# Layer norm by rows and a turn on TensorE for the first four batches, and a later place for the scaling of a bias row

**Profile.** The page is one execution under the profiler, slowest core; times in us unless marked ns, Lnnn a source line. Parts: engine busy times, 40 slices in busy tenths (PEclk is TensorE's granted clock), DMA queues, the critical chain, the costliest instruction groups (busy, mean ns, idle before and its releaser), DMA issues.

```text
span 1659.1 us, 29292 instructions
## 1 busy us (share of the span) xinstructions
PE 1604.2 (97%) x9032; PEld 1295.8 (78%) x9032; DVE 1039.1 (63%) x1893; ACT 761.2 (46%) x2649; POOL 762.4 (46%) x603
## 2 busy tenths in 40 slices
PE   6899999999999989999999999999987999999998
PEld 5688888888888767777777777777766878778777
DVE  7564356466564466666666666666677676676764
ACT  4312222122123567777777777777753333223332
POOL 4403113032030455555555555555557667666575
PEclk9899999999999999999999999999989999999999
DMA  9757758768697655555555555555652122122221
GB/s 318 216 160 187 236 167 235 244 197 241 209 234 219 170 158 154 153 153 154 154 152 155 155 155 154 156 155 156 176 172 77 70 83 101 51 101 78 73 101 51
DMA packets 207125, 262.57 MB, mean 158 GB/s; under 512 B 18305, under 2 KB 159233, under 8 KB 207074
## 3 DMA queue, kind: packets, MB, share of 16 engines
q1 hardware_dynamic: 207074, 261.91, 54.7%
HBM read 177.94 MB, written 83.91 MB: 158 GB/s over the span
## 4 chain that ended last, share of the span: by engine, by line
PE 77%; DVE 7%; POOL 7%; issue 6%; DMA 1%; ACT 1%; POOLq 0%; DVEq 0%; SPq 0%; ACTq 0%
PE bank L705 31%; PE bank L764 20%; PE bank L729 7%; PE bank L843 7%; PE bank L718 6%; PE bank L745 4%; POOL x L1626 3%; POOL a_full L1612 3%; DVE a_op_lo L1385 2%; DVE stats L1352 1%; PE bank L800 1%; DMA x_in<-in_x 1%; DVE parts L1394 1%; PE bank L859 1%; DMA cT_raw<-in_ctx 1%
## 5 line engine op out<-in xcount | busy, mean ns | idle before, releaser
L972 ACT ACTIVATE probs<-bank,neg_max 128x128 f32<-128x128 f32 x1024 | 362.8, 366 | 186.4 <-DVE neg_max L1269 186.4
L1559 POOL TENSOR_TENSOR probs<-probs,inv_sum 128x512 f32<-128x512 f32 x256 | 266.6, 1041 | 378.3 <-DVE inv_sum L1275 378.3
L1266 DVE TENSOR_REDUCE row_max<-bank 128x4 f32<-128x512 f32 x256 | 175.7, 687 | 111.0 <-PE bank L718 110.9
L705 PE MATMUL bank<-xT_hi,wq_hi 128*128 128x512 f32 x512 | 201.5, 394 | 10.7 <-issue 10.7
L972 ACT ACTIVATION_READ_ACCUMULATOR probs<-bank,neg_max 128x1 f32 x1024 | 207.8, 203 | 0.0
L1626 POOL TENSOR_TENSOR x<-x,parts 128x512 f32<-128x512 f32 x128 | 176.6, 1401 | 58.1 <-ACT parts L1055 52.1
L705 PE MATMUL bank<-xT_lo,wq_hi 128*128 128x512 f32 x512 | 200.3, 391 | 0.0
L705 PE MATMUL bank<-xT_hi,wq_lo 128*128 128x512 f32 x512 | 200.1, 391 | 0.0
L729 PEld LDWEIGHTS bank<-ident,probs 128*128 128x128 f32 x1024 | 120.6, 141 | 86.9 <-POOL probs L1559 33.3
L843 PE MATMUL bank<-w_op_hi,a_op_hi 128*128 128x512 f32 x448 | 180.7, 403 | 4.8 <-POOL w_op_lo L1532 3.7
L843 PE MATMUL bank<-w_op_lo,a_op_hi 128*128 128x512 f32 x448 | 175.8, 392 | 0.0
(11 more groups left out here) (121 smaller groups left out, 3479.1 us busy)
## 6 DMA issues: line engine op xcount, KB each, us to landing
q_stack<-queries SPq DMA_DIRECT2D x96, 512.0 KB, 6.6
cT_raw<-in_ctx SPq DMA_DIRECT2D x32, 512.0 KB, 6.3
x_nat<-in_x SPq DMA_DIRECT2D x32, 512.0 KB, 6.5
raw_x<-in_x_t SPq DMA_DIRECT2D x32, 512.0 KB, 6.2
queries<-ring_hi SPq DMA_DIRECT2D x64, 256.0 KB, 2.9
queries<-ring_lo SPq DMA_DIRECT2D x64, 256.0 KB, 3.7
x_in<-in_x SPq DMA_DIRECT2D x32, 512.0 KB, 8.8
attended<-x_out SPq DMA_DIRECT2D x32, 512.0 KB, 7.9
```

Source lines behind the costliest of these rows:

```text
L705: mm = nc.tensor.matmul(out, weights, data, start=(mm_of_group == 0), stop=(mm_of_group == GROUP_MM - 1))
L972: ins = nc.scalar.activation(m.probs[s % 4][:, j, :], m.score_ps[s % 2][:, j * P:(j + 1) * P], ACT.Exp, bias=m.neg_max[:, s, j:j + 1], sca ...
L1266: nc.vector.tensor_reduce(m.row_max[:, s, :], m.score_ps[s % 2][:, :].rearrange("p (g k) -> p g k", g=GROUPS), AX_X, ALU.max).then_inc(g.r ...
L1559: nc.gpsimd.tensor_tensor(m.probs[s % 4][:, :, :], m.probs[s % 4][:, :, :], m.inv_sum[:, s, :].unsqueeze(2).broadcast_to([P, GROUPS, P]), ...
```

**Old kernel.**

- median of 3 runs: 1661.11 us (1660.86 to 1661.49)
- the profiled execution's own time: 1660.98 us
- its span: 1659.1 us
- TensorE busy: 1604.2 us, 97% of the span
- VectorE busy: 1039.1 us, 63%
- ScalarE busy: 761.2 us, 46%
- GpSimd busy: 762.4 us, 46%
- TensorE on the chain that ended last: 77%
- load of `bo`, issue to landing: 10.0 us

**Task.**

```python
def _layernorm(x, axis=-1, eps=1e-05):
    m = jnp.mean(x, axis=axis, keepdims=True)
    v = jnp.var(x, axis=axis, keepdims=True)
    return (x - m) / jnp.sqrt(v + eps)

Q = _layernorm(x) @ Wq + bq
K = ctx @ Wk + bk
V = ctx @ Wv + bv
# 32 query heads of 32 columns, 8 key and value heads
w = softmax(Q K^T / sqrt(32))
y = (w V) @ Wo + bo
x = x + tanh(g_xattn[0]) * y
x = x + tanh(g_ffn[0]) * ffn(_layernorm(x))
```

**Modification.** For the first quad, x is no longer loaded transposed. Each batch is loaded by rows (as it was before, for the statistics), normed in place on VectorE in one operation, and turned on TensorE in eight 128 x 128 pieces into two banks of PSUM; ScalarE and VectorE take the high and low parts from there. The two K groups come behind two batches' turns each. The diagonals, the matrix of ones and their matmuls are gone. ScalarE splits the weights of Wq at other places in its order, and one low part of the context moves from GpSimd to VectorE. In attention batch 1 the scaling of `bo` moves from unit 3 to unit 5, GpSimd's two additions from units 4 and 6 to 6 and 7, and the first half of batch 0's output from unit 6 to 7.

```diff
@@ sync_program
-        if not i.at(0):
+        if not i.at(1) or b >= 2:
             need(sp, g.x_lo, i.n * QUAD + b - 1)
...
-        if not i.at(0):
+        if i.at(1) and b < 2:
+            sp.wait_ge(g.x_turned, 2 * b + 2)
+        elif not i.at(0):
             need(sp, g.stats_ready, (i.n * QUAD + b) * 2 - 2)
...
-    for b in range(QUAD):
-        load_xt(Step(0), b)
@@ tensor_program
+    def turn_first_x(b):
+        pe.wait_ge(g.xn_ready, b + 1)
+        if b >= 2:
+            pe.wait_ge(g.x_lo, b - 1)
+        for f in range(2):
+            for c in range(4):
+                k = 4 * f + c
+                mm = nc.tensor.transpose(m.first_x_ps[b % 2][f][:, c * P:(c + 1) * P], m.x_nat[b][:, k * P:(k + 1) * P], m.ident[:, :])
+            mm.then_inc(g.x_turned, 1)
...
-        elif i.at(0) and s == FIRST_K:
-            for half in range(2):
-                for b in (2 * half, 2 * half + 1):
-                    spread_moments(b)
-                project(i, s, half * GROUP_MM // 2, GROUP_MM // 2)
+        elif i.at(0) and s < FIRST_Q:
+            for b in (2 * (s - FIRST_K), 2 * (s - FIRST_K) + 1):
+                turn_first_x(b)
+            project(i, s, 0, GROUP_MM)
@@ scalar_program
+    def first_x_high(b):
+        act.wait_ge(g.x_turned, 2 * b + 2)
+        for turned, hi in first_x(m, b, 0):
+            ins = nc.scalar.activation(hi, turned, ACT.Copy)
+        ins.then_inc(g.x_hi, 1)
...
-            act.wait_ge(g.stats_ready, QUAD * 2)
+            act.wait_ge(g.x_turned, QUAD * 2)
...
-        if i.at(0) and s in (4, 5):
-            for w in (2 * s + 4, 2 * s + 5):
-                split_w(w)
...
-    x_high(Step(0), 0)
-    x_high(Step(0), 1)
-    split_w(8)
-    split_w(9)
-    x_high(Step(0), 2)
-    split_w(10)
-    x_high(Step(0), 3)
-    split_w(11)
+    for w in range(8, 12):
+        split_w(w)
+    first_x_high(0)
+    first_x_high(1)
+    split_w(12)
+    split_w(13)
+    first_x_high(2)
+    first_x_high(3)
+    split_w(14)
+    split_w(15)
@@ vector_program
+    def first_norm(b):
+        x = m.x_nat[b][:, :]
+        dve.wait_ge(g.rstd_ready, b + 1)
+        nc.vector.tensor_scalar(x, x, m.mean_var[b][:, 0:1], m.mean_var[b][:, 1:2],
+                                ALU.subtract, ALU.mult).then_inc(g.xn_ready, 1)
+
+    def first_x_low(b):
+        dve.wait_ge(g.x_hi, b + 1)
+        for (turned, lo), (_, hi) in zip(first_x(m, b, 1), first_x(m, b, 0)):
+            ins = nc.vector.tensor_tensor(lo, turned, hi, ALU.subtract)
+        ins.then_inc(g.x_lo, 1)
...
             if s == 6:
-                attended(a + (-1), 0)
+                if not a.at(1):
+                    attended(a + (-1), 0)
                 at_low(a, 0)
+            if a.at(1) and s == 7:
+                attended(Step(0), 0)
...
-                if s == 3:
+                if s == 5:
                     dve.wait_ge(g.gates_ready, 1)
                     dve.wait_ge(g.bo_loaded, DMA)
...
     split_w(2)
+    context_low(1)
     context_low(2)
...
-    dve.wait_ge(g.ident_ready, 1)
-    diagonals(0)
-    diagonals(1)
+    first_norm(0)
+    first_norm(1)
     row_stats(first, 3)
...
-    centre(first, 0)
-    scale(first, 0)
-    diagonals(2)
-    diagonals(3)
-    centre(first, 1)
-    scale(first, 1)
-    x_low(first, 0)
-    x_low(first, 1)
     split_w(8)
-    for b in (2, 3):
-        centre(first, b)
-        scale(first, b)
+    first_norm(2)
+    first_norm(3)
+    split_w(10)
+    first_x_low(0)
+    first_x_low(1)
     drain_low(first, 0)
     drain_low(first, 1)
-    split_w(10)
-    x_low(first, 2)
-    x_low(first, 3)
+    first_x_low(2)
+    first_x_low(3)
@@ gpsimd_program
-            if a.at(1) and s in (4, 6):
-                bias_x(Step(s // 2 - 2))
+            if a.at(1) and s >= 6:
+                bias_x(Step(s - 6))
...
-    for b in (1, 3):
-        context_low(Step(0), b)
+    context_low(Step(0), 3)
```

More of the change, by code:

```diff
@@ L169, in __init__ @@
         self.x_nat = [home(f"x_nat{i}", [P, EMBED], F32, at * KB) for i, at in enumerate((164, 168, 188, 192))]
-        self.raw_x = [home(f"raw_x{i}", [P, EMBED], F32, at * KB) for i, at in enumerate((32, 36, 156, 160))]
+        self.raw_x = [home(f"raw_x{i}", [P, EMBED], F32, at * KB) for i, at in enumerate((32, 36))]
         self.atT = [home(f"atT_{t}", [P, KC, P], F32R, (32 + 4 * i) * KB) for i, t in enumerate(("hi", "lo"))]
@@ L173, in __init__ @@
         self.k_stack = [home(f"k_stack{i}", [P, 4, 2, P], F32R, at * KB) for i, at in enumerate((40, 196))]
-        self.diagonals = [home(f"diagonals{i}", [P, 2, P], F32, (40 + i) * KB) for i in range(QUAD)]
         self.moments = [home(f"moments{i}", [P, P, 2], F32, (40 + i) * KB) for i in range(QUAD)]
@@ L182, in __init__ @@
         self.v_out = home("v_out", [P, QUAD, KVD], F32, 196 * KB)
-        self.ones = home("ones", [P, P], F32, 196 * KB)
         self.values = pair("values", [P, KVD])
@@ L212, in __init__ @@
         self.f_ps, self.u_ps = [bank[0], bank[7], bank[5], bank[1], bank[6]], bank[4]
-        self.spread_ps = bank[0:QUAD]
+        self.first_x_ps = [bank[0:2], bank[2:4]]
         self.moments_dram = nc.dram_tensor("moments_d", (BATCHES, P, 2), F32).ap()
@@ L231, in four @@
             return [sem(f"{name}{i}") for i in range(QUAD)]
-        self.c_loaded, self.xt_loaded, self.x_nat_loaded = four("c_loaded"), four("xt_loaded"), four("x_nat_loaded")
+        self.c_loaded, self.xt_loaded, self.x_nat_loaded = four("c_loaded"), two("xt_loaded"), four("x_nat_loaded")
         self.w_loaded = [sem(f"w_loaded{i}") for i in range(16)]
@@ L237, in __init__ @@
         self.moments_stored, self.moments_loaded = four("moments_stored"), four("moments_loaded")
-        self.ones_ready, self.diagonals_ready, self.spread = sem("ones_ready"), sem("diagonals_ready"), sem("spread")
+        self.x_turned = sem("x_turned")
         self.c_hi, self.c_lo, self.x_hi, self.x_lo = (sem(n) for n in ("c_hi", "c_lo", "x_hi", "x_lo"))
@@ L364, with nat_tile, first_x @@
 BLOCKS_LOADED, SUMS_MADE, SUMS_STORED = 3, (5, 6, 7, 8), 10
-def x_tile(tiles, i, b):
+def nat_tile(tiles, i, b):
     return tiles[b if i.at(0) else b % 2]
-def x_loads(i, b):
-    return 1 if i.at(0) else i.n * 2 + b // 2
+def first_x(m, b, t):
+    return [(m.first_x_ps[b % 2][f][:, :].rearrange("p (k t) -> p k t", k=KC // 2), m.xT[t][:, 4 * f:4 * f + 4, b, :])
+            for f in range(2)]
 def rows_of(t):
@@ L395, in load_xt @@
         src = args["x_t"][i.n * QUAD + b]
-        if not i.at(0):
+        if not i.at(1) or b >= 2:
             need(sp, g.x_lo, i.n * QUAD + b - 1)
-        sp.dma_start(x_tile(m.raw_x, i, b)[:, :], src).then_inc(x_tile(g.xt_loaded, i, b), DMA)
+        sp.dma_start(m.raw_x[b % 2][:, :], src).then_inc(g.xt_loaded[b % 2], DMA)
     def load_x_nat(i, b):
@@ L403, in load_x_nat @@
         src = args["x"][i.n * QUAD + b]
-        if not i.at(0):
+        if i.at(1) and b < 2:
+            sp.wait_ge(g.x_turned, 2 * b + 2)
+        elif not i.at(0):
             need(sp, g.stats_ready, (i.n * QUAD + b) * 2 - 2)
-        sp.dma_start(x_tile(m.x_nat, i, b)[:, :], src).then_inc(x_tile(g.x_nat_loaded, i, b), DMA)
+        sp.dma_start(nat_tile(m.x_nat, i, b)[:, :], src).then_inc(nat_tile(g.x_nat_loaded, i, b), DMA)
     def store_moments(i, b):
@@ L689, in project @@
                     if i.at(0):
-                        pe.wait_ge((g.c_lo_first, g.c_lo)[b % 2], b // 2 + 1)
+                        pe.wait_ge(*((g.c_lo_first, b + 1) if b < 3 else (g.c_lo, 1)))
                     else:
-                        need(pe, g.c_lo, i.n * QUAD + b - 1)
+                        need(pe, g.c_lo, i.n * QUAD + b - 2)
                 out = bank[:, part * KVD:(part + 1) * KVD]
@@ L929, in x_high @@
         need(act, g.projected, i.n * QUAD_GROUPS)
-        nc.scalar.activation(m.xT[0][:, :, b, :], x_tile(m.raw_x, i, b)[:, :].rearrange("p (k t) -> p k t", k=KC),
+        nc.scalar.activation(m.xT[0][:, :, b, :], m.raw_x[b % 2][:, :].rearrange("p (k t) -> p k t", k=KC),
                              ACT.Copy).then_inc(g.x_hi, 1)
+    def first_x_high(b):
[3 more added lines that the diff above has]
+        ins.then_inc(g.x_hi, 1)
     def drain_high(i, group):
@@ L1135, in x_low @@
         need(dve, g.x_hi, i.n * QUAD + b + 1)
-        nc.vector.tensor_tensor(m.xT[1][:, :, b, :], x_tile(m.raw_x, i, b)[:, :].rearrange("p (k t) -> p k t", k=KC),
+        nc.vector.tensor_tensor(m.xT[1][:, :, b, :], m.raw_x[b % 2][:, :].rearrange("p (k t) -> p k t", k=KC),
                                 m.xT[0][:, :, b, :], ALU.subtract).then_inc(g.x_lo, 1)
+    def first_norm(b):
[8 more added lines that the diff above has]
+        ins.then_inc(g.x_lo, 1)
     def drain_low(i, group):
@@ L1160, in row_stats @@
             return
-        need(dve, x_tile(g.x_nat_loaded, i, b), x_loads(i, b) * DMA)
+        need(dve, nat_tile(g.x_nat_loaded, i, b), (1 if i.at(0) else i.n * 2 + b // 2) * DMA)
         for h in range(2):
```

(10 more changed lines are left out.)

**Outcome.** The edit saved 0.66% of the run time.

The kernel after takes 1649.15 us (median of 6 runs, 1648.03 to 1652.29) against 1660.94 us before (1659.84 to 1661.49): a ratio of 0.9934, interval 0.9921 to 0.9946. That is 11.8 us by the medians. The profiled execution has a span of 1649.1 us, 10.0 us shorter than before's.

What follows compares the result with a forecast made beforehand. TensorE was taken to carry the time, busy for 97% of the span, so the gain is what leaves its gaps: 1661.1 - 8.6 (start) - 5.5 (attention batch 1), so 1647 us, range 1641 to 1654.

Steps and rivals of the forecast that it cites:

- The start: Before the queries: one pass by rows replaces each transposed pair, queries 6.7 us earlier plus most of 2.6 us of clock, 8 to 9 us.
- The queries' half clock behind the gap: Start: TensorE runs the first queries at half clock until about 54 us, 2.6 us lost, most of it to be saved.
- The queries start at 43 us instead of 49.6 us: Start: last low half ends at about 41 us, second K group at about 43 us, queries follow, 6.7 us earlier.
- the 2 us put aside in VectorE's order for GpSimd's port: Start: allowance of some 2 us in VectorE's new list of norms, statistics, weight splits and low halves.
- 2 MB of loads ahead of Wq fall away: Start: the change removes 2 MB of loads ahead of Wq; no size of its own given.
- The fewer passes of VectorE: Start: one pass by rows replaces each pair of transposed passes, 1.22 us a pass and two passes a batch before.
- Attention batch 1: VectorE's 5.6 us wait for the bias row and TensorE's half clock shrink: 5.5 us gained of about 7.
- The half clock there: Attention batch 1: TensorE falls to half clock after 5.3 us of idle time in 580 to 588 us, about 1.5 us more.
- What stays: Attention batch 1: row only nearly landed two units later, two successive GpSimd bias additions delay the divided probabilities; 5.5 of about 7 us counted.
- The way to slower: VectorE beside GpSimd holds back turns and K groups, queries at 52 us; additions stall attention 3 us more: 1666 us, slower 0.02.

**Why the prediction was right in direction and 2 us too low.**

The forecast was 1647 us with 1641 to 1654 us as range: 8.6 us from the start and 5.5 us from attention batch 1. Measured were 1649.15 us, a ratio of 0.9934 (0.9921 to 0.9946).

**The main cause of the gain is two gaps of TensorE that became smaller.** In the start the queries begin 3.7 us earlier (46.0 instead of 49.7 us) and at full clock, which saves 2.6 us more; in attention batch 1 the wait for the bias row falls from 5.6 to 2.6 us and no half clock follows it. With the later scaling of the bias row alone the kernel took 1655.41 us against 1661.67 us before; with the rewritten projections alone 1656.09 us. The two gains, 6.3 and 5.6 us, each uncertain by about 2 us, add up to the whole (11.8 us). In the traces the start gives 6.5 us from the first statistics to the first query drain, and 3.6 us of that go with the 2 MB of loads that fell away.

*The start was forecast at 8 to 9 us and gave about 6.* The last drain of the queries comes 6.2 us earlier in the trace. Step by step:

- *The queries' half clock behind the gap, 2.6 us, of which most was to be saved: right.* From the first query matmul to the first drain of a query group it was 8.2 us before and 5.6 us after. (The forecast let the half clock of before end at about 54 us; its matmuls come at full rate from 54.95 us on, and the 2.6 us hold.)
- *The queries start at 43 us instead of 49.6 us: they started at 46.0 us.* This is the term that was mis-sized, and within it the 2 us put aside in VectorE's order for GpSimd's port. The two norms and the split behind them took 3.62 and 3.38 us beside GpSimd's splits; with GpSimd held by one wait until that split was done they took 1.69 and 1.22 us. That is 4.1 us instead of 2 us. The low halves of x stand behind this work, and TensorE waits 4.3 us for them, with its clock at half behind the wait, so that the second sixteen turns (the 128x128 pieces of x of batches 2 and 3) took 3.24 us where the first sixteen took 1.97 us. This half clock had no term in the forecast. With GpSimd held, the queries started at 41.1 us and the kernel took 1645.20 us, under the forecast. The high parts that the first low halves need were there by 32.5 us; whether putting the split behind the low halves would do as well was not tried.
- The Trainium skill, in "SBUF — State Buffer", section "SBUF: two separate sides", says that VectorE's two-port fast modes, and its operations with two SBUF inputs where GpSimd reads SBUF, share a port pair with GpSimd, which one of the two holds for a whole instruction. The traces agree: a split with two SBUF inputs went from 1.22 to 3.38 us, while a low half with one input in PSUM took 0.6 us beside GpSimd and without it.
- *"2 MB of loads ahead of Wq fall away": said, but given no number.* It carries most of the earlier query start. With these loads put back, unread, the queries started at 49.2 us and the kernel took 1654.14 us: VectorE waited 3.3 us for the first piece of Wq, ahead of its second two norms. The fewer passes of VectorE, which the forecast put first, bring the queries earlier only because Wq is there in time for the new order: with the loads back and GpSimd held, it took 33.4 us from the first statistics to the first query drain, and 33.1 us in the old order with GpSimd held.
- In the kernel before, VectorE met GpSimd in the same way: the last two low parts took 6.65 us beside GpSimd's splits. Holding GpSimd there by one wait gave 2.35 us for them and a time of 1657.10 us against 1661.67 us. So 4.6 us of gain were to be had without the change, but they aren't the change's gain. From the first statistics to the first query drain it takes 37.8 us before, 33.1 us before with GpSimd held, 31.3 us after, 26.8 us after with GpSimd held: the rewriting, with its loads gone, gives 6.3 to 6.5 us, the hold 4.5 to 4.7 us, each whether the other is there or not.

*Attention batch 1 was forecast at 5.5 us, and that was about right.* Alone the later scaling gave 6.3 us by the medians, and 5.0 us in the trace between the last query drain and the last addition of the bias row. In the traces of before and after, that stretch differs by 3.9 us; against the kernel with the rewritten projections alone by 5.4 us. The load takes about 10 us to land; VectorE asked for the row 4.5 us behind its issue before and 7.1 us after. The half clock there was put at 1.5 us; by the windows 584 to 592 us of before (1.19 us at 0.50, 4.00 us at 0.65) it is 2.0 us. What stays was forecast in kind: 2.6 us of VectorE's wait for the row, and the two additions on GpSimd, 2.3 and 2.4 us, on the chain that ended last, with 3.0 us of idle TensorE where there were 5.3 us and half clock.

*The way to slower* (VectorE's new order holds back the turns, queries at 52 us; the additions stall the attention) came true in its first step alone: the second turns, and the K group behind them, were held back by 4.3 us. The queries still came at 46.0 us, and the additions didn't stall more than the wait had.

How much of the spread of after (1648.03 to 1652.29 us) is the clock in these gaps is open: one execution of it was traced. In the traced execution with the rewritten projections alone, which has the same start, the half clock fell on the first sixteen turns (3.17 us instead of 1.97 us) and not on the second: TensorE came later to its gap, which was 2.75 us, the clock stayed full there, and the queries started at 44.9 us. From the first statistics to the first query drain that is 30.1 us instead of 31.3 us, so about 1 us of the spread can come from this place.

**What to carry to other kernels.**

Count a load that is taken away ahead of others as an earlier arrival of everything behind it, and look at who waits for that: here 2 MB less put 3.6 us into the start, about half of what the rewriting gave there. When VectorE's work is laid out anew, lay out GpSimd's beside it: here the VectorE operations that read SBUF alone (the splits with two inputs, and the norm with one) were worth moving away from GpSimd's splits, those that read one input from PSUM could stand beside them, and one wait on the right count gave 4 to 4.6 us in each version of this kernel. A wait for a transfer in an in-order engine belongs as many steps behind the issue as the transfer takes to land (here 10 us, with 4.5 us left for it before and 7.1 us after), even where its users then come close together.

**What the runs showed of the hardware that was not expected.**

- VectorE's norm of a 128x1024 f32 tile with two scalars takes 0.80 us alone and took 2.75 us beside GpSimd's splits: it suffers though it has one tensor input. The low halves that read PSUM didn't suffer. GpSimd loses by it too: its three splits took 8.68 us there and 7.14 us when they were held.
- Gaps of nearly the same length cost differently. In two executions TensorE waited 2.83 and 2.99 us before the first sixteen turns, after the same V groups at full clock. With 2.83 us (after) they took 1.97 us, with 2.99 us (GpSimd held) 3.49 us. The length of the gap alone doesn't decide it: with 3.01 us, in the kernel with the loads back and GpSimd held, the clock stayed full and they took 1.97 us. Windows of the first and of the second, and the row of the third:

```profile
26.00:28.00 2.00, 2.00 (x16) 1.87 (x15) 1.93 (x7) 1.46 (x3) 0.44 (x1) 1.00 1.14 287
```

```profile
26.00:28.00 2.00, 2.00 (x12) 2.00 (x11) 1.93 (x7) 1.69 (x2) 0.87 (x2) 0.50 1.15 285
```

```profile
24.83 1.97 PE L893 MATMUL bank<-ident,x_nat 128*128 128x128 f32 x16 [3.01 <-DVE x_nat L1155]
```

The text above therefore charges a gap with the half-clock work that its own trace shows, not with a fixed price.
